# An output store in two row groups, 112 and 11 rows, with ScalarE's queue issuing some of them

**Profiler page.** How to read it: one execution, slowest core, us unless ns; L and a number is a source line. 1 busy time by engine, 2 the same in 40 slices (tenths; PEclk the granted TensorE clock), 3 DMA queues, 4 the chain that set the end, 5 groups by cost and what they waited for, 6 DMA issues and landing times.

```text
span 586.5 us, 10367 instructions
## 1 busy us (share of the span) xinstructions
PE 567.8 (97%) x3920; PEld 562.4 (96%) x3920; DVE 517.2 (88%) x1134; ACT 441.4 (75%) x664; POOL 199.7 (34%) x203
## 2 busy tenths in 40 slices
PE   8999999999999999999999999999999999999991
PEld 8989889999999999999999999999999999999991
DVE  6889898998989899898989989898998989888971
ACT  5788977959697795959779596876959688696840
POOL 0641236062342605234160523516053351403240
PEclk9999999999999999999999999999999999999997
DMA  8610000001010010101001010100101000000001
GB/s 308 240 34 2 0 2 22 32 2 53 1 46 8 14 40 1 53 1 44 11 6 47 1 53 1 42 13 3 51 2 53 1 20 9 6 22 1 2 27 52
DMA packets 6350, 19.43 MB, mean 33 GB/s; under 512 B 630, under 2 KB 999, under 8 KB 5916
## 3 DMA queue, kind: packets, MB, share of 16 engines
q1 hardware_dynamic: 6156, 18.75, 9.9%
q10 hardware_dynamic: 144, 0.02, 0.0%
HBM read 12.71 MB, written 6.05 MB: 32 GB/s over the span
## 4 chain that ended last, share of the span: by engine, by line
PE 82%; DVE 8%; ACT 5%; issue 2%; DMA 1%; POOL 1%; SPq 0%; DVEq 0%; ACTq 0%; POOLq 0%
PE ps L1352 78%; PE ps L1424 3%; DVE uc L1059 2%; DVE state L1108 1%; DVE state L1116 1%; DMA decay<-wtokT 1%; DVE state L1101 1%; ACT g L739 1%; ACT decay L710 1%; DVE g_l L1131 1%; DVE u_l L1083 0%; DVE u_l L1122 0%; ACT u_h L681 0%; ACT g_h L746 0%; ACT beta L723 0%
## 5 line engine op out<-in xcount | busy, mean ns | idle before, releaser
L443 POOL TENSOR_TENSOR v_l<-v,v_h 128x1230 fp32r<-128x1230 f32 x13 | 44.3, 3404 | 199.6 <-ACT v_h L613 199.6
L1352 PE MATMUL ps<-u_h,wg_h 128*128 128x370 f32 x270 | 91.4, 338 | 0.3 <-DVE u_l L1083 0.3
L1352 PE MATMUL ps<-w_sign,g_h 128*123 128x256 f32 x384 | 89.1, 281 | 0.8 <-DVE g_l L1131 0.8
L1352 PE MATMUL ps<-u_l,wg_h 128*128 128x370 f32 x270 | 89.7, 332 | 0.0
L1352 PE MATMUL ps<-u_h,wg_l 128*128 128x370 f32 x270 | 89.4, 331 | 0.0
L1352 PE MATMUL ps<-w_sign,g_l 128*123 128x256 f32 x384 | 89.2, 281 | 0.0
L1352 PE MATMUL ps<-xb_h,w_sign 128*128 128x370 f32 x256 | 86.2, 337 | 1.1 <-DVE xb_l L1094 1.1
L1352 PE MATMUL ps<-xb_l,w_sign 128*128 128x370 f32 x256 | 84.8, 331 | 0.0
L1059 DVE SCALAR_TENSOR_TENSOR uc<-ps,par,uc 128x368 f32<-128x368 f32 (+2 forms) x144 | 77.5, 592 | 1.6 <-ACT uc L662 0.9
L739 ACT ACTIVATE g<-ps,par,alpha 128x369 f32<-128x369 f32 x128 | 75.9, 699 | 2.7 <-PE ps L1352 2.6
L1352 PEld LDWEIGHTS ps<-w_sign,g_h 128*123 128x123 f32 x384 | 69.1, 184 | 1.1 <-ACT gate L670 1.0
(11 more groups left out here) (188 smaller groups left out, 1607.2 us busy)
## 6 DMA issues: line engine op xcount, KB each, us to landing
x_raw<-xT SPq DMA_DIRECT2D x16, 375.0 KB, 8.9
out<-sums SPq DMA_DIRECT2D x15, 369.0 KB
g<-wgT SPq DMA_DIRECT2D x1, 1152.0 KB, 10.2
sums<-w1T SPq DMA_DIRECT2D x1, 1024.0 KB, 12.6
sums<-w1N SPq DMA_DIRECT2D x1, 1024.0 KB, 7.8
decay<-wtokT SPq DMA_DIRECT2D x3, 256.0 KB, 4.4
uc<-wiT SPq DMA_DIRECT2D x1, 768.0 KB, 7.9
uc<-w2T SPq DMA_DIRECT2D x1, 512.0 KB, 4.1
```

The source lines that it names most:

```text
L443: pool.tensor_tensor(v_l[:, :, :, :].rearrange("p j k t -> p (j k t)"), v[:, :, :, :].rearrange("p j k t -> p (j k t)"), raw(v_h[:, :, :, ...
L1352: ins = pe.matmul(acc, a, b, start=(first and k == 0), stop=(last and k == len(pairs) - 1))
```

**Timings so far.**

- time, median of 3 runs: 589.04 us (588.75 to 589.4)
- profiled execution, its own time: 588.39 us
- its span: 586.5 us
- TensorE busy: 567.8 us, 97% of the span
- VectorE, ScalarE, GpSimd busy: 88%, 75%, 34%
- last tile's final add on VectorE (L1343): starts at 574.40 us, takes 0.42 us
- store of sequence 14 (L361): issued at 573.78 us, 0.24 us
- stores of tiles 1 and 2 of sequence 15 (L366): issued within 574.07 us and the 1.24 us after it

**Reference program.**

```python
h = tok(x)            # frames t, t+3, t+6 joined, times W, plus b: 369 rows of 256 per sequence
h = h + attn(layernorm(h))   # gate and u = x Wi; causal conv of 4 taps; two gates from u Wg;
                             # h[t] = alpha[t]*h[t-1] + xt[t]; gelu(gate) * h, times Wo
h = h + ffn(layernorm(h))    # weights as sign times mean |w|; 256 -> 1024, gelu, -> 256
return h              # (16, 369, 256)
```

**Change tried.** Every store of 123 rows becomes two DMAs, one of rows 0 to 111 and one of rows 112 to 122. For sequences 0 to 14 the sync engine issues both. For the three tiles of sequence 15 the sync engine issues the first group and ScalarE's queue the second, at the end of ScalarE's program, each after the wait for its tile. The counts of `out_stored` that others wait for are doubled with it.

```diff
+OUT_ROWS = (slice(0, 112), slice(112, TT))
...
             def store(n, p):
                 need(sp_eng, out_ready, n + 1)
-                sp_eng.dma_start(out[n], outb[0:TT, p]).then_inc(out_stored[p], 16)
+                for rows in OUT_ROWS:
+                    sp_eng.dma_start(out[n][rows], outb[rows, p]).then_inc(out_stored[p], 16)
 
             def store_tiles(n, p, tiles):
                 for t in tiles:
                     sp_eng.wait_ge(tile_ready, t + 1)
-                    sp_eng.dma_start(out[n][:, t], outb[0:TT, p, t]).then_inc(out_stored[p], 16)
+                    rows = OUT_ROWS[0]
+                    sp_eng.dma_start(out[n][rows, t], outb[rows, p, t]).then_inc(out_stored[p], 16)
...
-            sp_eng.wait_ge(out_stored[0], 16 * (NSEQ // 2))
-            sp_eng.wait_ge(out_stored[1], 16 * (NSEQ // 2 - 1 + NT))
+            sp_eng.wait_ge(out_stored[0], 32 * (NSEQ // 2))
+            sp_eng.wait_ge(out_stored[1], 32 * (NSEQ // 2 - 1 + NT))
...
-                    pool.wait_ge(out_stored[p], 8 * (n - p))
+                    pool.wait_ge(out_stored[p], 16 * (n - p))
...
-                    pool.wait_ge(out_stored[p], 8 * (i - p))
+                    pool.wait_ge(out_stored[p], 16 * (i - p))
...
                 if part == 3:
                     ffn_hi(n, part)
+            rows = OUT_ROWS[1]
+            for t in range(NT):
+                act.wait_ge(tile_ready, t + 1)
+                act.dma_start(out[n][rows, t], outb[rows, n % 2, t]).then_inc(out_stored[n % 2], 16)
...
-            dve.wait_ge(out_stored[p], 16 * (NSEQ // 2 - 1))
+            dve.wait_ge(out_stored[p], 32 * (NSEQ // 2 - 1))
```

**After the run.** The kernel now needs 1.5% less time.

The changed kernel takes 580.06 us (579.75 to 580.57) against 588.89 us of the kernel before on the same chip: ratio 0.985, 95% interval 0.9833 to 0.9867. That is 8.8 us less. The profiled execution went from 588.39 to 579.84 us, and its span from 586.5 to 578.0 us, 8.5 us less. TensorE is as busy as it was (567.6 us against 567.8 us).

What follows compares the result with a forecast made beforehand. TensorE, 97% busy, bounds the kernel until a narrow store drain at the end; 738 KB written wide would land by 577.6 to 579.0 us, cutting the span 8.1 us, giving 580.9 us, range 579.2 to 583.2.

Steps and rivals of the forecast that it cites:

- the strongest way to no gain: At the end: 70 GB/s limits writing, not engine count; the drain stays, about 589.5 us; no chance of its own given.
- The sum: At the end: 738 KB at 308 GB/s take 2.4 us, stores land at 577.6 to 579.0 us, span about 578.4 us.
- a landing time of its own: Last piece, issued about 574.9 us: 2.7 us as for the small parameter load, or 4.1 us for 512 KB of w2T.
- 0.3 us had been allowed: Sync queue ahead of the last tile: added issues may delay the last piece by 0.3 us.
- the fall of the profiled span, 8.1 us: Whole kernel: span about 578.4 us against 586.5 us, 8.1 us less.
- the stores in mid-kernel: First fourteen sequences: stores leave beside TensorE work that does not wait for them; nothing expected there.
- issue time of 0.25 to 0.45 us per store: Added issues, on the sync queue ahead of the last tile and on ScalarE's queue, idle by then: 0.25 to 0.45 us each.
- the 72 GB/s that I had reckoned with: Last sequence's tiles alone split: sequence 14's 369 KB stay on 3 engines at 72 GB/s, needing 5.1 us.
- the range I had given for it: Last sequence's tiles alone split: last store lands near 580.5 to 581.5 us, kernel takes 582.5 to 584 us.

**Why the prediction was right.**

**The main cause.** The kernel ended with a transfer that used 3 of 16 DMA engines, because its stores had 123 rows; stores of 112 rows use all of them. Between the last computation and the end the sync engine waited 10.7 us for the output; after the change it waits 1.8 us, and the kernel takes 580.06 us against 588.89 us. Cutting the stores one row earlier, 111 and 12 rows, with the same number of DMAs on the same queues, gave 587.8 us: almost all of the gain hangs on that one row. 123 is 3 times 41 and 111 is 3 times 37, while 112 is 16 times 7.

The profile also counts packets, the single pieces that the DMA engines move, and they fit this. The three lines are of the kernel before, of the changed kernel, and of the one with 111 and 12 rows:

```profile
DMA packets 6350, 19.43 MB, mean 33 GB/s; under 512 B 630, under 2 KB 999, under 8 KB 5916
DMA packets 6782, 19.43 MB, mean 34 GB/s; under 512 B 1062, under 2 KB 1431, under 8 KB 6348
DMA packets 6566, 19.43 MB, mean 33 GB/s; under 512 B 846, under 2 KB 1215, under 8 KB 6132
```

A row of the output is at least 1 KB, so the added packets under 512 bytes carry no rows. The kernel has 18 output stores: 432 more small packets are 24 for each store cut into 112 and 11 rows, 216 more are 12 for each cut into 111 and 12. If a store ends with one small packet on each engine that it uses, this is 16 + 11 - 3 = 24 and 3 + 12 - 3 = 12. That reading is inferred; it also comes out where only three stores were cut into 112 and 11 rows (72 more) and where four were (96 more).

The Trainium skill, in "DMA: Bandwidth & Descriptors", section "Why a DMA increments its semaphore by 16 and not by 1", says that a DMA runs on the largest number of engines, up to 16, that divides the slowest dimension of both its sides; by that rule it is 3 for 123 and for 111 rows, 16 for 112. The traces agree, with a DMA share near 0.19 for 123 and for 111 rows (3.0 engines) and of up to 0.95 for 112.

**The end is a wait for width, not for bandwidth.** The prediction read 3 engines from a share of 0.18 to 0.20, and took the 70 GB/s for a limit of these engines and not of writing. Two longer stretches bear this out, of the kernel before:

```profile
574.00:586.00 12.00, 0.00 (x0) 0.00 (x0) 0.79 (x3) 0.00 (x0) 0.00 (x0) 0.67 0.19 62
```

and of the changed kernel:

```profile
574.00:577.00 3.00, 0.00 (x0) 0.00 (x0) 0.91 (x3) 0.00 (x0) 0.00 (x0) 1.00 0.81 244
```

The last two columns are DMA share and GB/s. 0.19 of 16 is 3.0 engines at 62 GB/s, 20 GB/s each; 0.81 of 16 is 13 engines at 244 GB/s, 19 GB/s each. Over the whole drain an engine moves about as much as before, and four times as many work. So the strongest way to no gain, that writing itself is capped near 70 GB/s and the kernel takes 589.5 us, did not come.

**The sum.** Here the number came out better than the reasoning. The prediction let most of the 738 KB be written, at 308 GB/s, before the last store is issued at 574.9 us, and then gave this store a landing time of its own, 2.7 to 4.1 us, read from two loads: a last landing at 577.6 to 579.0 us, and a span of 578.4 us. Measured were a last landing at 577.5 us and a span of 578.0 us. But the store of sequence 14, half of the volume, was issued only at 573.9 us. By 575 us 16 + 196 = 212 KB had moved of some 756 KB (738 KB of 1024 bytes each), and 536 KB moved between 575 and 577 us, with the engines at shares of 0.95 and 0.81. The last store did not land alone; it queued behind the rest. What set the end was the whole volume: 756 KB at 244 GB/s is 3.1 us from about 574 us on, and everything had landed 0.4 us after that. The run in which the sync engine issued every store bears this out: its last store was issued at 576.0 us, 0.7 us later than in the changed kernel, and landed at 577.7 us, less than 0.2 us later. That the predicted path ended at nearly the same time as this one is luck; that the engines' width ends the long wait is not.

In the prediction's own terms the last issue of the sync engine began at 575.3 us, 0.4 us later than put, since the issues of the added stores stand before it (0.3 us had been allowed) and the final add came 0.1 us later. From there it took 2.2 us until everything had landed, less than the smaller of the two loads (2.7 us). The predicted 580.9 us is 0.8 us above the 580.06 us measured. Half of that is the span. The other half comes from taking the fall of the profiled span, 8.1 us, off the median: before, the median lay 2.5 us above that span, after the change 2.1 us.

**What each part of the change brought.** With only the last sequence's three tiles in two groups the kernel took 584.7 us, against 588.64 us before: 3.9 us. With the store of sequence 14 in two groups as well it took 579.86 us: another 4.8 us. Those are the 738 KB still to be written when TensorE is nearly done, and they bring all of the gain. The prediction expected nothing from the stores in mid-kernel, and that held: with sequences 0 to 13 left whole the loads of the next sequence landed in 8.9 us (median), with all split in 3.9 us, and the times were 579.86 and 580.06 us. In both kernels, before and after, the only wait on these loads is one of 0.3 us on ScalarE.

**ScalarE's queue.** The prediction gave it no gain of its own, only issue time of 0.25 to 0.45 us per store. With all stores issued by the sync engine the kernel took 580.1 us, the same. The last issue then ended 0.6 us later, but the DMA engines still had earlier stores to move. The Trainium skill says in "DMA: Bandwidth & Descriptors", section "Rules for kernel authors", that spreading DMAs over issuing engines does not add bandwidth and only saves issue time; the run agrees, and here the saved issue time is hidden too.

**What to carry to other kernels.**

Where the last wait of a kernel is for its output, read the DMA share in that stretch beside the GB/s. Here the share sat near a whole number of sixteenths, 3 of them, while the computation was over, and that was a narrow transfer and not a slow memory; 123 rows cut into 112, a multiple of 16, and a rest of 11 were worth the second issue (10.7 us of waiting became 1.8 us). Only the transfers that are still in flight behind the last computation need it; the same split on the fourteen earlier stores made the loads beside them land 5 us sooner and moved the time by nothing. Check the row count itself: 111 rows kept the drain, 112 removed it. And add up what is still to be written, at the rate of the wide transfer, before counting on the landing time of the last piece alone.

**What the runs showed that was not expected.**

- With groups of 111 and 12 rows the sync engine's issues themselves became slow: the two last took 2.58 us together, one of them 1.49 us, while its shortest took 0.25 us. In the kernel before, with 123 rows on as few engines, the same two were through within 1.24 us, the wait for the last tile among it. What held them back was not tried.
- A small rest of rows costs next to nothing: the fifteen stores of 11 rows and 33 KB that the sync engine issues in the changed kernel, and the three from ScalarE, add issues of 0.3 to 0.6 us each, and nothing in the times shows them.
- The tail of a wide and a narrow store together ran slower than the narrow stores alone: 44 to 65 GB/s between 578 and 581 us with only the last sequence's tiles split, against 71 to 80 GB/s in the kernel before. Why was not tried. At the 72 GB/s that I had reckoned with, these three microseconds would have moved 44 KB more, which is 0.6 us of the 0.7 us by which that run came out above the range I had given for it.
- The busy share counts engines at work, not how fast each is. At nearly the same share the kernel before moved 46 GB/s from 576 to 577 us (0.22, 13 GB/s for each busy engine) and 80 GB/s from 580 to 581 us (0.20, 25 GB/s each); with 111 and 12 rows a share of 0.53 moved 84 GB/s, 10 GB/s each. What slows an engine in such stretches was not tried.
